# An adjacency kernel: the first piece of x is loaded by ScalarE's DMA queue instead of SyncE's

### What is the reference?

```python
agg = jnp.matmul(jnp.matmul(adj, x), W_agg)      # adj 8192x8192, x 8192x128, W_agg 128x128
agg = jax.nn.relu(agg)
s = jax.nn.sigmoid(w)[:, None]                   # w 8192
x = _layernorm(x + s * agg + (1.0 - s) * x)      # over the 128 features, no scale or shift
```

### What was edited?

SyncE's program no longer issues the load of piece 0 of x. ScalarE's program issues it, as its first instruction, ahead of its table load; destination, source and semaphore are the same. All other pieces of x and all units of adj stay on SyncE's queue.

```diff
             for n in range(UNITS):
-                if n in X_PIECE:
+                if n in X_PIECE and n > 0:
                     load_x(X_PIECE[n])
                 if n == UNITS - 1:
                     load_pieces(n, last_piece_landed)
@@ -332,6 +332,9 @@
                 act.dma_start(out_rows[b], rows[b % 2].rearrange("p t d -> p (t d)"))\
                    .then_inc(out_stored[b % 2], 16)
 
+
+            act.dma_start(x_stage[:, 0, :, :].rearrange("p t d -> p (t d)"), x_rows[0])\
+               .then_inc(x_landed[0], 16)
 
             act.wait_ge(eps_ready, 1)
             nc.scalar.activation(guess[:, 0:1], eps[:, 0:1], ACT.Copy)
```

### What does the profiler show before the change?

How to read it: one execution, slowest core, us unless ns; L and a number is a source line. 1 busy time by engine, 2 the same in 40 slices (tenths; PEclk the granted TensorE clock), 3 DMA queues, 4 the chain that set the end, 5 groups by cost and what they waited for, 6 DMA issues and landing times.

```text
span 724.9 us, 8576 instructions
## 1 busy us (share of the span) xinstructions
PE 716.5 (99%) x3236; PEld 595.6 (82%) x3236; DVE 639.8 (88%) x601; ACT 556.8 (77%) x480; POOL 50.7 (7%) x20
## 2 busy tenths in 40 slices
PE   8999999999999999999999999999999999999996
PEld 6888888888888888888888888888888888888886
DVE  6899998999998999899988889989898989889895
ACT  6778887778788787777878778787887777777773
POOL 0000000000001101011010101101010001010010
PEclk9999999999999999999999999999999999999999
DMA  8999999999999999999999999999999999999930
GB/s 367 421 420 419 420 421 419 414 419 418 419 423 420 421 423 420 419 369 404 369 386 384 363 415 363 394 378 367 416 357 412 366 422 364 389 397 356 413 115 28
DMA packets 42088, 277.47 MB, mean 383 GB/s; under 512 B 4800, under 2 KB 5184, under 8 KB 9408
## 3 DMA queue, kind: packets, MB, share of 16 engines
q1 hardware_dynamic: 39888, 273.01, 93.9%
q10 hardware_dynamic: 2160, 3.93, 1.4%
HBM read 272.73 MB, written 4.19 MB: 382 GB/s over the span
## 4 chain that ended last, share of the span: by engine, by line
PE 98%; DMA 1%; DVE 1%; ACT 0%; issue 0%; SPq 0%; ACTq 0%; DVEq 0%
PE y_acc L565 95%; PE agg L547 2%; DMA adj_raw<-adj_groups 1%; PE y_acc L604 1%; DVE x_stage L403 0%; ACT adj_high L246 0%; DVE stats L422 0%; ACT x_stage L281 0%; DVE moments L425 0%; ACT x_stage L327 0%; SPq L217 0%; DVE half_var L450 0%; DVE x_stage L501 0%; DVE product L490 0%; DVE x_stage L479 0%
## 5 line engine op out<-in xcount | busy, mean ns | idle before, releaser
L374 DVE TENSOR_TENSOR adj_low<-adj_raw,adj_high 128x2048 fp32r<-128x2048 f32 (+1 forms) x300 | 585.1, 1978 | 71.4 <-ACT adj_high L246 66.9
L246 ACT ACTIVATE adj_high<-adj_raw 128x2048 fp32r<-128x2048 f32 (+1 forms) x300 | 493.4, 1664 | 144.2 <-PE y_acc L565 100.0
L565 PE MATMUL y_acc<-adj_high,x_high 128*128 128x512 f32 x1016 | 280.0, 391 | 1.2 <-ACT adj_high L246 1.2
L565 PE MATMUL y_acc<-adj_high,x_low 128*128 128x512 f32 x1016 | 278.4, 389 | 0.0
L565 PE MATMUL y_acc<-adj_low,x_high 128*128 128x512 f32 x1016 | 271.7, 389 | 0.0
L565 PEld LDWEIGHTS y_acc<-adj_high,x_low 128*128 128x128 f32 x1016 | 190.7, 188 | 39.7
L565 PEld LDWEIGHTS y_acc<-adj_low,x_high 128*128 128x128 f32 x1016 | 190.6, 188 | 39.8 <-DVE adj_low L374 0.4
L565 PEld LDWEIGHTS y_acc<-adj_high,x_high 128*128 128x128 f32 x1016 | 189.6, 188 | 40.1 <-issue 1.6
L639 POOL TENSOR_TENSOR residual<-x_high,x_low 128x512 f32<-128x512 f32 x16 | 50.5, 3155 | 645.8 <-DVE rows L403 245.2
L547 PEld LDWEIGHTS agg<-weights,y_t 128*128 128x128 f32 x124 | 16.3, 191 | 1.8 <-DVE y_t L398 0.6
L312 ACT ACTIVATE rows<-rows,shift,rstd 128x128 f32<-128x128 f32 x32 | 13.2, 485 | 5.3 <-DVE shift L470 5.3
(11 more groups left out here) (37 smaller groups left out, 65.9 us busy)
## 6 DMA issues: line engine op xcount, KB each, us to landing
adj_raw<-adj_groups SPq DMA_DIRECT2D x255, 1024.0 KB, 8.4
x_stage<-x_rows SPq DMA_DIRECT2D x16, 256.0 KB, 17.2
out_rows<-rows ACTq DMA_DIRECT2D x8, 256.0 KB, 7.1
out_rows<-x_stage ACTq DMA_DIRECT2D x7, 256.0 KB, 7.3
adj_raw<-adj_groups SPq DMA_DIRECT2D x2, 512.0 KB, 5.6
out_rows<-x_stage SPq DMA_DIRECT2D x2, 128.0 KB, 1.7
weights<-w_agg SPq DMA_DIRECT2D x1, 64.0 KB, 16.6
gate_logits<-gate_w SPq DMA_DIRECT2D x1, 32.0 KB, 16.9
```

The source lines that it names most:

```text
L246: nc.scalar.activation(adj_high[:, ring_slot, part], adj_raw[:, slot, part], ACT.Copy).then_inc(high_ready, end - first)
L374: nc.vector.tensor_tensor(adj_low[:, n % RING, part], adj_raw[:, n % SLOTS, part], adj_high[:, n % RING, part].bitcast(F32), ALU.subtract)\
L565: return nc.tensor.matmul(y_acc[:, bank_of(b), :], x_part[:, x_before + c, :], adj_part[:, n % RING, c * BLOCK:(c + 1) * BLOCK], start=sta ...
```

### What were the times without the change?

| what | value |
|---|---|
| median of 3 runs | 726.63 us (726.62 to 726.66) |
| the profiled execution's own time | 726.65 us |
| its span in the profile | 724.9 us |
| PE busy | 716.5 us, 99% of the span |
| DVE busy | 639.8 us, 88% |
| ACT busy | 556.8 us, 77% |
| chain that ended last | PE 98%, DMA 1%, DVE 1% |
| HBM read over the span | 272.73 MB |

### What did the forecast say?

TensorE was taken to bound the kernel from its first product. Between 0.43 us won and 0.5 to 0.6 us lost, the latter somewhat likelier, it settled on 0.2 us later: 726.8 us, within 726.2 to 727.4 us.

### Faster or slower?

About level: a run takes 0.23% more time than it did.

| | before | after |
|---|---|---|
| median of 22 runs | 726.69 us | 727.73 us |
| lowest to highest | 726.57 to 727.64 us | 727.38 to 730.57 us |
| ratio after / before | | 1.0023 (95% interval 1.0016 to 1.0029) |
| the profiled execution, its span | 726.65 us, 724.9 us | 729.19 us, 727.4 us |

The times after the change lie in three groups: 12 runs from 727.38 to 727.75 us (mean 727.58), 7 from 728.69 to 729.27 us and 3 from 730.41 to 730.57 us. Before, all 22 are within 726.57 to 727.64. The means are 728.45 and 726.77 us, 1.69 us apart: 0.81 us is the distance of the lowest group from before, and 0.87 us is what the two upper groups add. The means of the three groups, 727.58, 729.08 and 730.47 us, lie 1.50 and 1.38 us apart.

What follows compares the result with a forecast made beforehand.

Steps and rivals of the forecast that it cites:

- What bounds the kernel: TensorE bounds the kernel, running without a gap from its first product at 7.38 us; the change can only move that start.
- The 0.43 us of earlier issue: On SyncE's queue, the first adj unit is issued 0.43 us earlier, at 0.74; most is lost sharing DMA engines.
- The price of sharing: Before TensorE's first product: row-by-row service puts x's 0.63 us split ahead of the unit's; start about 0.5 us later.
- The clock: Longer TensorE idling before its first product halves its clock for one 2.7 us unit: 729.8 us; slower by over 0.2%: 0.03.

### Why was the prediction wrong?

**The main cause.** Since the change, the first piece of x (256 KB), which is split into high and low parts (by ScalarE first) before TensorE can use the first adj unit (1 MB), lands at 6.73 us instead of about 3.4 us. ScalarE's and SyncE's queues are served row for row by the same 16 DMA engines (62 rows of x beside 58 rows of adj between 4 and 5.5 us), so the 128 rows of x, 2 KB each, finish only with the 128 rows of 8 KB of that unit. The unit itself lands 0.44 us later than before. TensorE's first product then starts at 8.54 us instead of 7.38, and from there on it is busy to the end, so the delay is not made up. With x as 256 rows of 1 KB, the same bytes, it landed at 9.12 us and the kernel took 731.77 us (a fall of TensorE's clock included); with a lead of 0.72 us for x over the unit, still on ScalarE's queue, x was split at 3.43 us, TensorE started at 7.44 us and the kernel took 727.18 us. A second cause comes on top: after the longer idle time TensorE's granted clock fell to half in the profiled run, which cost 1.5 us at the end. The middle group of times lies 1.50 us above the lowest and fits one such stretch; the highest, 2.89 us above, was not profiled.

**What bounds the kernel: right.** The forecast said that TensorE runs without a gap from its first product, so that only this start can move. The start moved by 1.16 us between the two profiled runs. From the first product to the end every profiled run at full clock took the same, 717.3 to 717.6 us. The runs of the lowest group and those with four more warm-up matmuls became 0.8 to 0.9 us slower on average. That is some 0.3 us less than the start moved in the profiled runs, and where the others won it is not shown.

**The 0.43 us of earlier issue: rightly discounted, but by too little.** The forecast had it mostly lost in sharing the engines. In fact the unit landed 0.44 us later, near 6.54 instead of 6.10 us. From 1.5 to 3 us only 0.16 MB moved against 0.38 MB before the change, and 0.22 MB is 0.5 us at 422 GB/s.

**The price of sharing: right in mechanism, too small in size.** The forecast named it: row-by-row service, x landing about when the unit does, and ScalarE's split of x in front of the split of the unit. It put the landing near 6.0 us and the start 0.5 us later. It weighed this against the 0.43 us won, which it had itself just mostly discounted, and settled on 0.2 us, 726.8 us, with 727.4 us as the upper bound. The size of this term is the step that failed, and it would have failed without any fall of the clock: with four more warm-up matmuls, which kept the clock at full in the profiled run and all 11 runs within 727.36 to 727.77 us, the median was still 727.54 us. Measured, the delay of the start is made of three terms in the profiled runs:

| term | us |
|---|---|
| the unit lands at 6.54 instead of 6.10 | 0.44 |
| x lands after the unit, at 6.73 | 0.19 |
| the split of x ahead of the unit's split (6.82 to 7.35) | 0.53 |
| sum (8.54 - 7.38) | 1.16 |

The third is what was forecast. The first two, 0.63 us together, were put at nothing: the forecast took the end of both transfers to be fixed by their 1.25 MB and the first issue at 0.74 us. Yet it depended on how the transfers begin: x, issued at 0.74 us on ScalarE's queue beside SyncE's, moved its first row only after 2.7 us, where it had begun at 1.7 to 1.8 us before the change.

**The clock: named, but given too small a chance.** The forecast had a fall of the clock as its remote case, with 0.03 for anything over 0.2% slower, and priced it at 2.7 us, a whole unit at half clock. It had no row that showed a fall. In the profiled run TensorE idled 1.92 us before its first product (1.24 us before the change), the clock was then at half from about 9.5 us until shortly before 13 us, and the first unit took 4.41 us instead of 2.72, so 1.69 us, of which 1.5 us were left at the end. 10 of 22 runs lay at 728.69 us or above. With 16 warm-up matmuls instead of 12 the start stayed at 8.54 us, the idle time fell to 1.05 us, and all 11 runs lay between 727.36 and 727.77 us. That shows the upper groups to be a matter, at least in part, of TensorE's activity before the first product. The idle time by itself does not order the kernels: with the unit issued first and x behind it on one queue, four of ten runs were at 728.7 us though the profiled run, at 727.13 us, had idled just 0.99 us; with the lead for x, where the profiled run had idled 0.47 us, two of ten lay at 728.32 and 730.59 us; before the change, with 1.24 us, none of 22 lay above 727.64. What else counts stays open. Nor was a run of the highest group profiled.

**A rival that fell in part.** ScalarE's queue is not slow by itself: with the lead, x was split 0.06 us earlier than before the change. Yet beside a load that SyncE issues at the same moment it moved its first row about 1 us late. How much of the late landing this makes was not measured.

### What carries over to other kernels?

A small load that a chain waits for was best issued first here, with some lead, on the queue of the large one; at the same moment on another queue it began late and was then served row for row, and what counted was the number of its rows more than its bytes. Before moving an issue to save 0.4 us, look at what both transfers must move, and at which of them is needed first: here x was needed 0.63 us of ScalarE's time ahead of the unit. Where the first product may come later, look also at what TensorE does up to that moment, since one fall of the clock (1.5 us at the end here) cost more than the later start itself (1.16 us); four more warm-up matmuls, which ran up to 1.05 us before the first product, left no such run of 11.

### What did the runs show of the hardware that was not expected?

- Issued later, landed earlier: the first adj unit landed near 6.54 us when issued at 0.74 us together with x on another queue, and at 6.16 us when issued at 1.46 us behind x. Issued alone first on one queue, with x behind it, it landed near 5.54 us, and x at 6.16 us, against 6.73 us with two queues although x was then issued 0.43 us earlier. With two queues the first row of x began after 2.7 us instead of 1.7 to 1.8. Why two queues start more slowly together was not taken apart.
- Once both queues moved, the turns between them were of one row (58 to 62 rows, and with x in 256 rows 93 to 92 packets from 6 to 8 us). The Trainium skill, page "DMA: Bandwidth & Descriptors", section "Queues, rings and completion order", says that an engine changes between queues by packets of typically 9 to 17 descriptors. If the 8 rows of x that fall to each of 16 engines (128 / 16) had gone in one such turn, doubling their number would hardly have moved the landing; it moved by 2.39 us, of which 0.5 us is a later first row. Here the measurement decides: one row a turn.
- Rows of 2 KB for the first adj unit shared the engines more evenly (83 rows to 71 between 3 and 4 us) and brought x 1.3 us forward, but the unit itself landed at 7.0 us instead of 6.54. The reason stays open.
- The clock column reads 1.00 from the start of every trace, yet the first warm-up matmuls began 0.43 us apart, the pace of the products in the stretch at 0.50, and only later ones 0.24 us apart: from 5.05 us before the change, from 6.19 with 16 warm-ups, and in none of the twelve with the lead for x. So the column does not show the clock of the first microseconds; the pace does.
